# A two-layer hypergraph and attention kernel: one matmul group ahead of the spread of the scores, and another order of the set-up

## The edit

In a round, TensorE does the first group of the X products (z10_product(r, 0)) before it spreads the scores and not behind; VectorE copies score_i in one instruction, once all four tiles of z2 are in PSUM, and not in two. In the set-up, the load of W2 is issued once adj of sample 0 has landed; the rounding of x to node_hi moves from ScalarE to VectorE, where it and its remainder stand between the second and the third of the four degree sums; VectorE does the edges ahead of W1's remainders; ScalarE issues the loads of Wk and Wv behind the edges; and GpSimd's sum of x and b2 (prepare_resid) waits for the edges' remainders.

```diff
--- before.py
+++ after.py
@@ -479,6 +479,7 @@
                 eng.wait_ge(b2_loaded, 16)
                 eng.tensor_scalar(b2_row[:, :], b2_row[:, :], 0.5, None, ALU.mult).then_inc(b2_halved, 1)
                 eng.wait_ge(b2_halved, 1)
+                eng.wait_ge(edge_lo_ready, NT)
                 prepare_resid(0)
                 for n, (k, hi, lo, c0) in enumerate(hops):
                     eng.wait_ge(wk_hi_ready, n + 1)
@@ -506,6 +507,7 @@
         @block.scalar
         def _(eng):
             eng.dma_start(w1_raw, W1.rearrange("(t p) d -> p t d", p=P)).then_inc(w1_loaded, 16)
+            eng.wait_ge(adj_loaded, 16)
             eng.dma_start(w2_raw, W2.rearrange("(t p) h -> p t h", p=P)).then_inc(w2_loaded, 16)
 
             def load_later_weights():
@@ -656,10 +658,9 @@
 
             def layer0():
                 copy_adjT(0)
-                split_x(0)
                 split_w1()
+                split_edges(0, 0)
                 load_later_weights()
-                split_edges(0, 0)
                 copy_w2()
                 split_turn(0)
                 split_wk()
@@ -956,9 +957,8 @@
 
             def z2_low(r):
 
-                for part in (slice(0, NT - 1), slice(NT - 1, NT)):
-                    eng.wait_ge(z2_psum, 4 * r + part.stop)
-                    eng.tensor_copy(score_i[:, part], ps[:, 4 + part.start:4 + part.stop, D + 2]).then_inc(score_i_ready, 1)
+                eng.wait_ge(z2_psum, 4 * (r + 1))
+                eng.tensor_copy(score_i[:, :], ps[:, 4:4 + NT, D + 2]).then_inc(score_i_ready, 1)
                 wait(eng, leaky_ready, 4 * r)
                 eng.tensor_scalar(bias_j[:, :], ps[:, 4:4 + NT, D], score_dots[:, 3:4], None,
                                   ALU.add).then_inc(bias_j_ready, 1)
@@ -1028,12 +1028,15 @@
 
             def layer0():
                 make_incidence(0)
-                sum_degrees(0, range(NT))
+                sum_degrees(0, (0, 1))
+                eng.wait_ge(x_loaded, 16)
+                eng.tensor_copy(node_hi[:, :, 0:D], x_sb[:, :, :]).then_inc(x_hi_ready, 1)
+                x_low(0)
+                sum_degrees(0, (2, 3))
                 degrees(0)
-                x_low(0)
                 transpose_incidence(0)
+                edges(0)
                 w1_low()
-                edges(0)
                 scale_w2()
                 widen_beta()
                 scale_mixT(0)
@@ -1283,8 +1286,8 @@
 
                 if not first_layer:
                     eng.wait_ge(hop_ready, 4 * r)
-                for t in range(NT):
-                    eng.wait_ge(score_i_ready, 2 * r + 1 + t // (NT - 1))
+                eng.wait_ge(score_i_ready, r + 1)
+                for t in range(NT):
                     last = eng.transpose(ps[:, SI_BANK, tile(t)], score_i[:, t:t + 1].to_broadcast([P, P]), ident[:, :])
                 last.then_inc(si_psum, 1)
 
@@ -1356,8 +1359,8 @@
                 if first_layer:
                     scatter1(s)
                 z2_product(r)
+                z10_product(r, 0)
                 spread_scores(r, first_layer)
-                z10_product(r, 0)
                 if first_layer:
                     hidden(s)
                 z10_product(r, 1)
```

## The program it belongs to

```python
def hypergraph_conv(x, adj, W, b):                     # layer 0, per sample
    H = (adj != 0)                                     # incidence, C x C
    w = adj.reshape(N, -1)[:, :C]                      # adj's first row
    xw = jnp.einsum('ncd,hd->nch', x, W)
    Dn = 1 / jnp.einsum('nce,ne->nc', H, w)            # 0 where the sum isn't positive
    Be = 1 / H.sum(axis=1)
    m = Be[:, :, None] * jnp.einsum('nce,nch->neh', H, xw)
    return Dn[:, :, None] * jnp.einsum('nce,neh->nch', H, m) + b

# layer 0
h = layer_norm(relu(hypergraph_conv(x, adj, W1, b1)), gamma, beta)
X = layernorm(x + (hypergraph_conv(h, adj, W2, b2) + x))
# layer 1
Xw = X @ Wv + bv
sj = Xw @ aw[:d, 0]
si = Xw @ aw[d:, 0]
e = leaky_relu(sj[:, None, :] + si[:, :, None] + ab[0], 0.2)
alpha = adj * exp(e)
T = alpha / (alpha.sum(-1) + 1e-12)
H = X @ Wk[0] + (T @ X) @ Wk[1] + (T @ T @ X) @ Wk[2] + bk.sum(0)
out = layernorm(X + relu(H))
```

## The kernel as it stood

| | us |
|---|---|
| median of 3 runs | 854.79 (852.73 to 855.49) |
| the profiled execution, its own time | 855.28 |
| the span of its profile | 853.5 |
| PE busy | 810.6 (95%) |
| DVE (VectorE) busy | 716.7 (84%) |
| ACT (ScalarE) busy | 536.4 (63%) |
| POOL (GpSimd) busy | 181.7 (21%) |

### Its profile

The page is one execution under the profiler, slowest core; times in us unless marked ns, Lnnn a source line. Parts: engine busy times, 40 slices in busy tenths (PEclk is TensorE's granted clock), DMA queues, the critical chain, the costliest instruction groups (busy, mean ns, idle before and its releaser), DMA issues.

```text
span 853.5 us, 15341 instructions
## 1 busy us (share of the span) xinstructions
PE 810.6 (95%) x5632; PEld 750.5 (88%) x5632; DVE 716.7 (84%) x1810; ACT 536.4 (63%) x1006; POOL 181.7 (21%) x156
## 2 busy tenths in 40 slices
PE   4979999999999999999999999999999999999975
PEld 4877998989899898989989898998989898898964
DVE  5786998989899898989989898998989799897664
ACT  3636558585765758576575857657585765858352
POOL 2311213121221312112131211213121121312100
PEclk9989999999999999999999999999999999999987
DMA  7260522508052250706126080622508062200001
GB/s 205 85 136 14 87 62 68 107 1 161 14 107 68 70 104 1 161 14 112 63 61 113 1 161 14 111 63 73 102 1 161 14 110 64 62 14 1 26 1 49
DMA packets 150571, 60.66 MB, mean 71 GB/s; under 512 B 119264, under 2 KB 137824, under 8 KB 150496
## 3 DMA queue, kind: packets, MB, share of 16 engines
q1 hardware_dynamic: 148640, 57.59, 31.9%
q10 hardware_dynamic: 1856, 2.10, 0.8%
HBM read 51.26 MB, written 8.42 MB: 70 GB/s over the span
## 4 chain that ended last, share of the span: by engine, by line
PE 55%; DVE 30%; issue 6%; ACT 5%; POOL 2%; DMA 1%; DVEq 0%; SPq 0%; ACTq 0%; POOLq 0%
PE ps L1167 51%; DVE square L854 4%; DVE resid L936 3%; DVE edge_lo L835 3%; DVE stats L940 2%; DVE z L1003 2%; DVE turn_lo L731 2%; DVE inc L809 2%; PE ps L1244 2%; DVE z L1017 2%; DVE XT_lo L731 1%; DMA x_sb<-in_x_dram 1%; PE ps L1288 1%; POOL square_sum L464 1%; ACT turn_hi L611 1%
## 5 line engine op out<-in xcount | busy, mean ns | idle before, releaser
L1167 PE MATMUL ps<-node_hi,inc 128*128 128x256 f32 (+1 forms) x496 | 81.0, 286 | 2.9 <-ACT node_hi L644 2.9
L1167 PE MATMUL ps<-node_lo,inc 128*128 128x256 f32 x496 | 79.7, 283 | 0.0
L473 POOL TENSOR_TENSOR rstd<-var_eps,minus_half 128x4 f32<-128x4 f32 x16 | 23.5, 1466 | 263.0 <-DVE var_eps L926 263.0
L731 DVE TENSOR_TENSOR att_lo<-expo,att_hi 128x512 fp32r<-128x512 f32 x64 | 73.6, 1188 | 4.1 <-ACT att_hi L605 3.7
L578 ACT ACTIVATE incT<-adjT 128x2048 fp32r<-128x2048 f32 x15 | 28.8, 1917 | 71.5 <-issue 71.5
L1167 PEld LDWEIGHTS ps<-node_hi,inc 128*128 128x128 f32 x496 | 69.1, 192 | 3.3 <-ACT node_hi L644 3.0
L731 DVE TENSOR_TENSOR hid_lo<-hid,hid_hi 128x512 fp32r<-128x512 f32 x64 | 44.2, 691 | 31.9 <-ACT hid L628 31.9
L1167 PEld LDWEIGHTS ps<-node_lo,inc 128*128 128x128 f32 x496 | 68.7, 192 | 0.0
L1167 PE MATMUL ps<-wk_hi,XT_hi 128*128 128x260 f32 (+1 forms) x256 | 67.7, 346 | 1.0 <-DVE XT_lo L731 1.0
L1167 PE MATMUL ps<-wk_hi,XT_lo 128*128 128x260 f32 (+1 forms) x256 | 66.5, 341 | 0.0
L542 ACT ACTIVATE edge_hi<-ps,Be 128x256 fp32r<-128x256 f32 x128 | 51.6, 470 | 23.5 <-PE ps L1167 12.7
(11 more groups left out here) (156 smaller groups left out, 2357.7 us busy)
## 6 DMA issues: line engine op xcount, KB each, us to landing
adj_sb<-in_adj_dram SPq DMA_DIRECT2D x16, 1024.0 KB, 5.4
adj_blocks<-in_adj_dram SPq DMA_DIRECT2D x56, 256.0 KB, 6.1
x_sb<-in_x_dram SPq DMA_DIRECT2D x16, 512.0 KB, 6.6
out_dram<-out_sb SPq DMA_DIRECT2D x16, 512.0 KB, 3.2
square<-in_adj_dram SPq DMA_DIRECT2D x16, 256.0 KB, 5.2
square_sum<-Dn_rows SPq DMA_DIRECT2D x16, 256.0 KB, 3.2
adjT<-in_L_gnn_W_dram ACTq DMA_DIRECT2D x2, 512.0 KB, 9.6
Dn_rows<-Dn_turned SPq DMA_DIRECT2D x64, 0.5 KB
```

Of the source, the lines that this page charges most:

```text
L731: eng.tensor_tensor(dst, src, high.bitcast(f32), ALU.subtract).then_inc(done, 1)
L1167: last = eng.matmul(dst[:, 0:width], stationary, moving, start=(n == 0), stop=(n == len(terms) - 1))
```

## Forecast, written ahead of the run

The prediction took TensorE as nearly always busy in fourteen rounds of about 50 us. From 854.8 us it took 2.2 us for the set-up and 1 us for the rounds: 851.6 us, range 847.5 to 854.8.

## On the chip

Faster: a run takes 1.4% less time than it did.

The changed kernel takes 843.34 us (median of 4 runs, 839.83 to 844.45) against 854.9 us before (median of 4 runs, 852.73 to 855.49): a ratio of 0.9864, 95% interval 0.9834 to 0.9895. It is 11.6 us faster, where 3.2 us were forecast, and outside the range of 847.5 to 854.8 us. The span of its profile is 842.6 us against 853.5 us.

What follows compares the result with a forecast made beforehand.

Steps and rivals of the forecast that it cites:

- the wait that goes: Rounds, TensorE before the spread of score_i: its 5.9 us wait for VectorE's copy, 0.42 us a round, goes.
- The step that failed: Rounds, TensorE's weight load: the gain is stood again waiting for GpSimd's sum of squares; 0.05 to 0.1 of 0.42 us kept.
- only 0.13 us a tile in hidden: Rounds, ScalarE in hidden: it waits 0.13 us a tile for TensorE, and there makes up a Prelu some 0.2 us later.
- the stand itself: Rounds, TensorE before the spread: its matmuls stand 0.42 us a round, 5.9 us in all.
- The set-up was forecast with 2.2 us: Set-up: scatter1 and all behind it start earlier; 2.2 us taken, once, perhaps 1.2 if x lands no earlier.
- The mechanism: Set-up, VectorE's incT pass: moving GpSimd's sum of x and b2, which lies over it, behind the edges gives back 2.2 us.
- the cost of the cast of x on VectorE: Set-up: the cast of x moves onto VectorE ahead of incT and costs about 1.1 us.
- not 2.4: Set-up, start of scatter1: 2.2 + 1.3 - 1.1 = 2.4 us earlier, from the moved sum, W1's remainders and the cast.

## Review

### Why the prediction was wrong

**The main cause: in each of fourteen rounds TensorE no longer stands for VectorE's copy of the scores, and that time is really gained.** The period of a round fell from 49.80 to 49.20 us, 8.4 us of the 10.9 us of span in fourteen rounds. With the order of the rounds changed alone and the set-up as it was, the period was the same 49.20 us and the kernel took 844.42 us, a ratio of 0.9871 (0.9848 to 0.9894); VectorE's merged copy alone left it at 854.16 us.

**The direction, and the wait that goes, were right.** The prediction said that a group of X products ahead of the spread hides the wait for the copy. TensorE's matmuls stood 5.9 us in fourteen rounds for it, and after the change that wait is nil.

**The step that failed: that nearly all of it would be lost again at the sum of squares.** The prediction said that TensorE's gain would turn into waiting for GpSimd's sum, because ScalarE, which feeds GpSimd, has no gap before the squares and is held up only 0.13 us a tile in hidden. It took the room from the end of one eviction to the start of the next (230.23 to 230.36 us in the kernel before). The durations of ScalarE's rows overlap: an eviction of 128x512 is shown with 0.69 us, and the next can start 0.57 us after it. ScalarE can do a tile of two evictions in 1.15 us where TensorE, in the order before, gave it one every 1.40 us, so that the room is 0.25 us a tile, twice the 0.13, and about 0.75 us over the three tiles behind the first. The changed kernel can use it because hidden's products reach ScalarE earlier, without the stand ahead of them. Counted from the start of the last pair of TensorE's z2 products, the products that give the scores (223.32 us before, 218.22 after), ScalarE now begins its Prelu 0.25 us later (2.26 against 2.01 us) and its squares 0.58 us earlier (11.20 against 11.78 us). The sums of squares on TensorE come 0.52 us earlier (17.86 against 18.38 us), and the weight load's wait for it rose by 1.3 us in fourteen rounds only, from 6.3 to 7.6.

**A second term was too small: the stand itself.** The prediction took it as the 0.42 us a round that the rows of the matmuls show, so it had at most 5.9 us to give, and 8.4 were measured. Start to start it is more. From the last pair of z2's products to the first product of hidden it was 2.65 us before and 1.97 us after, 0.68 us less. Of these, 0.16 us went to the wait for the squares (15.89 against 15.73 us from the first product of hidden to the sums), and 0.52 us were kept. That is the gain in twelve of the fourteen rounds; in the other two the kernel before stood longer, which makes the mean 0.60 us. Three other kernels with the old order of the rounds (the merged copy alone, the set-up alone changed, and one with an extra eviction) had periods of 49.73 to 49.76 us, so the order alone brings some 0.55 us a round.

The room was tested by itself. An extra eviction of about 0.5 us on ScalarE at the start of hidden, in the order before, left the period at 49.75 us. In the changed kernel the same eviction made the round 0.5 us longer where the clock stayed up and 2.0 us longer where it did not (869.78 us in all). So ScalarE had the room before and the change has used it: ScalarE and GpSimd now set the period together with TensorE.

The Trainium skill states the overlap of ScalarE's instructions: the page ScalarE: Activation LUTs, in What ACT_TABLE_LOAD costs, gives an activation with a bias read from a tile about 280 ns + 0.833 ns a column, and says that back-to-back activations overlap by about 93 ns. For 512 columns that is an estimate of 706 ns for one and 613 ns from start to start. The traces show 0.69 and 0.57 to 0.58 us: the overlap is there, a little larger, and the measured figures decide.

**The set-up was forecast with 2.2 us and brought about twice that.** With the set-up changed alone the kernel took 849.72 us, a ratio of 0.9954, 3.9 us. The mechanism was the forecast one: with GpSimd's sum of x and b2 moved away, VectorE's pass that makes incT takes 1.22 us in place of 3.41. Before, that pass ended 1.07 us after GpSimd's sum (18.21 against 17.14 us). The Trainium skill, SBUF — State Buffer, section SBUF: two separate sides, says that VectorE's two-port operations and GpSimd share one pair of ports under an exclusive lock, so that one of them waits for the whole of the other. The trace agrees as far as it goes: 1.07 us is a little under the 1.22 us that the pass takes alone. What was off is the cost of the cast of x on VectorE, put in with 1.1 us. It took 0.69 us, and it could start at 10.96 us where ScalarE's had started at 12.48, since x had landed (that it landed earlier because W2 was no longer loaded beside it fits, but no run shows it alone). So incT began only 0.34 us later (15.14 against 14.80), and scatter1, the first products that need the edges, came 3.0 us earlier and not 2.4. And TensorE's clock added to it in this pair of profiles: before, TensorE stood 2.3 us ahead of scatter1, and the granted clock was 0.50 from 22 to 24 us; after, it stood 0.7 us and the clock stayed at 1.00. The products of the hidden layer so started 4.3 us earlier (25.14 against 29.48). That the fall is gone is in part luck: in another kernel, whose set-up is the same up to that point, TensorE stood 2.3 us too and the clock stayed at 1.00.

**Not forecast: the last round, and what the two parts do to each other.** Behind the fourteenth round 1.6 us were lost in the profile. About 0.5 us of it is the change itself: the last round has no hidden layer in which ScalarE could catch up, so the X group ahead of the spread delays the Prelu for good. The rest is TensorE's clock in that round: the products of z2 took 5.4 us at the lower clock (801.74 to 807.11) against 4.25 us before (814.23 to 818.48), where only half of them ran at it. With the last round put back into the old order the kernel took 841.87 us against 843.34, ratios 0.9868 and 0.9864, so the cost of it is not resolved in time. The ratios of the two parts alone, 0.9954 and 0.9871, multiply to 0.9826, or 14.9 us (13.9 by the medians); together they gave 0.9864, or 11.6 us. In the profiles the parts bring 6.4 and 8.2 us of span, and together 10.9. Of these missing 3.7 us, 1.4 lie in the first round: from the first transposes of X to the square sums of sample 1 it takes 26.5 us with the set-up alone changed (86.94 - 60.44) and 27.95 us in the changed kernel (88.39 - 60.44), with a granted clock of 0.92 and 0.84 between 60 and 80 us. Another 1.2 us lie behind the fourteenth of the periods (the set-up alone gains 0.3 us there, the rounds alone lose 0.7, both together lose 1.6), where the clock differs from run to run too. Why the rest is missing is open.

### What to carry to other kernels

Take the room of an engine, and the length of a stand, from start to start of its instructions where it runs back to back, not from the gaps between the rows: here the gaps showed half of ScalarE's room and little more than half of what TensorE's stand cost (0.36 against 0.68 us). A wait of the busiest engine for a small result is worth hiding behind work that needs nothing, as long as the engine that uses the result has room to catch up before the next meeting point; in a round without that room the same order costs time. And before the room is spent, ask what the next 0.5 us would cost: here it cost four times that in twelve of fourteen rounds, through the clock.

### What the runs showed of the hardware

- The granted clock can fall after a short stand. In the changed kernel with 0.5 us more on ScalarE, TensorE stood 0.61 us, did eight matmuls of one column in 1.05 us and stood 0.21 us; from 446 us, 1.2 us after its long matmuls had begun again, the granted clock was 0.56 and then 0.58 over 4 us. This made twelve of fourteen rounds 51.2 us long in place of 49.7; in one of the other two, after the same stand of 0.61 us, it stayed at 1.00. In the changed kernel itself TensorE's matmuls do not stand there, and the granted clock is 1.00 over 100 to 700 us.
- The same stand does not always bring the fall: with 2.3 us of standing ahead of scatter1 the granted clock between 20 and 25 us was 0.68 in the kernel before, and 1.00 in the kernel before with the extra eviction. Its square sums start 1.8 us earlier than in the kernel before at sample 0 and 2.2 us at sample 1, with nearly the same period.
- GpSimd's tensor operation of 2.79 us beside VectorE's pass of 1.22 us made that pass 3.41 us long; with the operation moved away it took 1.22 us.
- Instructions of ScalarE overlap in the trace: evictions of 128x512 with a duration of 0.69 us started every 0.57 us.
